# Load order, bias row, zero matmuls and engine orders of a two-layer graph kernel on eight cores

## What was changed

The head weights are loaded ahead of x of batches 2 and 3, the bias row behind the first layer's weights. There are 18 zero matmuls in place of 14. TensorE's list has `gathered(0)` straight behind the adjacency, and `turn_w(0)` and `turn_w(1)` ahead of the neighbour products. The lists of the four computing engines are written anew from beginning to end (the same calls, some on another engine), with their PSUM banks, the order of the heads in the second layer and the explicit waits between TensorE's calls. GpSimd has 55 calls instead of 50: nine of the sixteen `normalise` of the heads instead of six, and the low parts of h of batch 2, of the first half of the head weights and of the hidden layer of units 0 and 1. VectorE gives up 18 calls and takes 14 others, among them `features2_high` of three batches, `setup_bias` and `x_plus_bias(0)`. Excerpts:

```diff
             load_first()
             load_adjacency()
-            load_first_bias()
             load_wij(0)
             load_wij(1)
+            load_first_bias()
             load(1)
-            load(2)
-            load(3)
             load_a_heads()
             load_head(0)
             load_head(1)
             load_head(2)
             load_head(3)
+            load(2)
+            load(3)
             load_layer2()
...
-            warm_up(14, 0)
+            warm_up(18, 0)
             turn_adjacency()
+            gathered(0)
+            pe.wait_ge(degrees, 2)
             turn_h1(0)
-            pe.wait_ge(degrees, 2)
             spread_bias()
-            gathered(0)
             own_products(0)
-            neighbour_products(0)
             turn_w(0)
             turn_w(1)
-            turn_h1(1)
-            gathered(1)
-            turn_w(2)
-            turn_w(3)
+            neighbour_products(0)
             pe.wait_ge(deg_b_ready, 2)
             head_rows(0)
+            turn_w(2)
             head_rows(1)
+            pe.wait_ge(x1_ready, 1)
+            turn_w(3)
+            turn_h1(1)
             head_rows(2)
             head_rows(3)
+            gathered(1)
+            turn_columns()
+            turn_h2(0)
...
-            affine_1(0, 1)
             affine_1(0, 0)
+            adjacency_high()
+            h1_high(0)
             setup_degrees()
-            h1_high(0)
             wij_high(0)
+            aht_high(0)
             h1t_high(0)
             wij_high(1)
-            aht_high(0)
-            setup_bias()
+            affine_1(1, 0)
+            wv_high(0)
+            keep_wt(0)
+            keep_wt(1)
             affine_1(1, 1)
...
             statistics_1(0)
             shift_1(0)
+            affine_1(0, 1)
             adjacency_full()
-            adjacency_high()
             adjacency_low()
+            h1_low(0)
             own_scaled(0)
-            h1_low(0)
...
```

More of the change, by code:

```diff
@@ L122, in gnn_block_kernel @@
         BANK_AD = 0
[L123 to L139, removed]
+        BANK_BIAS = 2
+        BANK_WT = [0, 4, 5, 3]
+        BANK_COLUMNS = 2
+        BANK_HEADROWS = 2
+        BANK_H1T = [0, 6, 1, 0]
+        BANK_AH = [1, 3, 0, 1]
+        BANK_X1 = [3, 6, 1, 5]
+        BANK_H2T = [7, 4, 5, 1]
+        BANK_L2 = [2, 6, 4, 0]
+        BANK_OT = [4, 7, 7, 0, 1]
+        BANK_FF = [1, 2, 5, 4, 5]
+        BANK_Y = [7, 6, 7, 2, 3]
+        BANK_WH = [[4, 0, 6, 2], [2, 6, 2, 2], [6, 0, 6, 2]]
+        BANK_ROWS = [[3, 2, 0, 5], [2, 7, 5, 0], [4, 4, 1, 4]]
+        BANK_PT = [[3, 0, 5, 6, 0], [4, 1, 1, 0, 0], [4, 4, 5, 2, 0], [2, 4, 0, 6, 0], [5, 7, 7, 4, 2]]
+        BANK_PV = [[4, 5, 4, 0, 0], [3, 1, 1, 1, 0], [6, 4, 5, 6, 0], [5, 0, 0, 3, 0], [4, 1, 7, 3, 6]]
+        HEAD_ORDER = [[3, 2, 1, 0], [0, 1, 2, 3], [0, 2, 1, 3], [0, 1, 3, 2]]
         def tiles(k):
@@ L402, in _ @@
             wij_low(0)
+            place_a(0)
+            rstd_1(1)
+            place_a(1)
+            place_a(2)
             wij_low(1)
[L404 to L407, removed]
+            place_a(3)
+            wv_low(0)
+            rstd_2(0)
             h1_low(1)
-            place_a(2)
             rstd_1(2)
-            place_a(3)
+            x_plus_bias(1)
             rstd_1(3)
-            x_plus_bias(1)
-            rstd_2(0)
+            h1_low(2)
             rstd_2(1)
+            h1_low(3)
             x_plus_bias(2)
-            h1_low(3)
-            normalise(2, 0)
+            rstd_2(2)
+            normalise(0, 0)
+            normalise(1, 0)
             x_plus_bias(3)
-            normalise(3, 0)
-            normalise(1, 0)
             wo_low(1)
             wo_low(0)
-            rstd_2(2)
+            x1_plus_beta(0)
+            rstd_2(3)
+            normalise(2, 1)
+            normalise(0, 1)
             pt_low(2, 1)
-            rstd_2(3)
             w1_low()
-            normalise(0, 2)
             ht_low(2, 1)
+            w2_low()
+            normalise(3, 2)
+            normalise(0, 3)
+            x1_plus_beta(1)
             out_plus_b2(0)
-            w2_low()
-            x1_plus_beta(0)
-            x1_plus_beta(1)
             ht_low(0, 2)
+            hidden_low(0)
             normalise(1, 3)
+            x1_plus_beta(2)
             rstd_3(0)
             normalise(3, 3)
-            x1_plus_beta(2)
+            x1_plus_beta(3)
+            normalise(2, 3)
             out_plus_b2(1)
             pt_low(4, 2)
+            hidden_low(1)
             rstd_3(1)
             out_plus_b2(2)
-            x1_plus_beta(3)
             out_plus_b2(3)
@@ L446, in _ @@
             rstd_3(2)
-            hidden_low(4)
             rstd_3(3)
@@ L662, in _ @@
             features(0, 0)
+            gathered(2)
+            rows_of(1, 0)
+            rows_of(0, 0)
             pe.wait_ge(x1_ready, 2)
-            features(1, 0)
-            rows_of(0, 0)
+            features(2, 0)
             pe.wait_ge(h1t_lo, 3)
[L667 to L670, removed]
             own_products(2)
-            pe.wait_ge(z_ready[1], 1)
-            gathered(3)
-            pe.wait_ge(wh_lo[1], 1)
@@ L675, in _ @@
-            turn_h2(1)
             neighbour_products(2)
             turn_h1(3)
+            pe.wait_ge(z_ready[0], 1)
+            features(1, 0)
+            pe.wait_ge(x1_ready, 3)
+            gathered(3)
             pe.wait_ge(wh_lo[0], 1)
+            turn_h2(1)
+            own_products(3)
+            pe.wait_ge(aht_lo, 4)
             features(0, 1)
-            own_products(3)
-            rows_of(1, 1)
-            pe.wait_ge(aht_lo, 4)
             turn_p(2, 0)
             neighbour_products(3)
-            pe.wait_ge(x1_ready, 3)
+            pe.wait_ge(wh_lo[1], 1)
@@ L686, in _ @@
             rows_of(0, 1)
-            pe.wait_ge(wh_lo[2], 1)
-            turn_p(3, 0)
[L689 to L694, removed]
+            turn_p(0, 0)
+            pe.wait_ge(pt_lo[2], 1)
+            turn_p(1, 0)
+            head_out(2, 0)
+            rows_of(1, 1)
+            pe.wait_ge(z_ready[0], 2)
+            turn_p(3, 0)
+            pe.wait_ge(pt_lo[1], 1)
@@ L695, in _ @@
+            head_out(0, 0)
             head_out(1, 0)
-            pe.wait_ge(pt_lo[0], 1)
-            head_out(0, 0)
             pe.wait_ge(x1_ready, 4)
+            head_out(3, 0)
+            pe.wait_ge(hh_ready[2], 1)
             features(1, 1)
+            pe.wait_ge(wh_lo[0], 2)
+            features(2, 1)
+            pe.wait_ge(hh_ready[3], 1)
+            turn_h2(2)
             pe.wait_ge(hh_ready[1], 1)
-            head_out(3, 0)
+            layer2(3, 0)
+            pe.wait_ge(wh_lo[1], 2)
@@ L715, in _ @@
-            rows_of(0, 2)
-            turn_p(2, 1)
             layer2(1, 0)
-            layer2(3, 0)
             pe.wait_ge(pt_hi[2], 2)
-            rows_of(1, 2)
-            pe.wait_ge(pt_lo[0], 2)
             turn_p(3, 1)
             pe.wait_ge(z_ready[0], 3)
+            turn_p(0, 1)
+            layer2(0, 0)
+            pe.wait_ge(pt_lo[1], 2)
+            head_out(1, 1)
+            pe.wait_ge(z_ready[1], 3)
             head_out(0, 1)
-            pe.wait_ge(pt_lo[1], 2)
+            pe.wait_ge(pt_lo[3], 2)
@@ L726, in _ @@
+            rows_of(2, 0)
+            head_out(3, 1)
+            pe.wait_ge(z_ready[2], 1)
             head_out(2, 1)
-            pe.wait_ge(z_ready[1], 3)
-            rows_of(2, 0)
             pe.wait_ge(w2h_lo, 1)
-            head_out(1, 1)
-            head_out(3, 1)
-            pe.wait_ge(hh_ready[2], 2)
             features(1, 2)
+            pe.wait_ge(hh_ready[0], 2)
+            turn_p(0, 2)
+            pe.wait_ge(wh_lo[0], 3)
+            features(2, 2)
             pe.wait_ge(hh_ready[1], 2)
@@ L735, in _ @@
             turn_h2(3)
-            pe.wait_ge(hh_ready[0], 2)
-            features(2, 2)
+            pe.wait_ge(hh_ready[2], 2)
+            head_out(0, 2)
+            pe.wait_ge(wh_lo[1], 3)
+            features(0, 3)
+            turn_p(4, 0)
+            pe.wait_ge(wh_lo[2], 3)
+            layer2(0, 1)
+            turn_p(1, 2)
             pe.wait_ge(hh_ready[3], 2)
-            turn_p(4, 0)
-            pe.wait_ge(wh_lo[1], 3)
+            rows_of(1, 3)
+            pe.wait_ge(pt_lo[4], 1)
@@ L741, in _ @@
+            rows_of(0, 3)
             layer2(1, 1)
[L742 to L748, removed]
+            pe.wait_ge(hh_ready[0], 3)
+            head_out(4, 0)
+            pe.wait_ge(pt_lo[1], 3)
+            head_out(1, 2)
+            pe.wait_ge(z_ready[0], 4)
+            turn_p(2, 2)
             layer2(2, 1)
             pe.wait_ge(z_ready[1], 4)
-            turn_p(1, 2)
@@ L767, in _ @@
             pe.wait_ge(pt_lo[2], 3)
-            ffn_hidden(0)
             head_out(2, 2)
             pe.wait_ge(wh_lo[0], 4)
+            features(1, 3)
+            pe.wait_ge(ot_lo, 1)
+            rows_of(2, 1)
+            pe.wait_ge(hh_ready[1], 3)
+            ffn_hidden(0)
```

(334 more changed lines are left out.)

190 lines of the change are left out of this document (59 added, 131 removed).

## What the kernel has to compute

```python
h = relu(layernorm(x))                       # x: (32, 256, 256), adj: (256, 256)
mi, mj = h @ Wi.T, h @ Wj.T
x = x + deg * (mi + b) + adj @ mj            # deg = adj.sum(axis=1)
h = relu(layernorm(x))
# graph attention, 4 heads
Wh = h @ W_heads[k]
e = leaky(f1[:, None] + f2[None, :]); e = where(adj > 0, e, -1e9)
hh_k = elu(softmax(e) @ Wh)                  # f1, f2 = Wh @ a
# second attention layer on the four heads side by side, one head
out = elu(attention(concat(hh_k), W_out, a_out))
y = relu(out @ w1 + b1) @ w2 + b2 + out
x = x + layernorm(y) * gamma + beta
```

## Where the time went without the edit

| | before |
|---|---|
| median of 3 runs | 155.68 us (154.67 to 156.56) |
| profiled execution, its own time | 155.98 us |
| span of its slowest core (core 1) | 154.1 us |
| spans of the eight cores | 150.3 to 154.1 us |
| TensorE busy | 141.9 us, 92% |
| VectorE busy | 131.1 us, 85% |
| ScalarE busy | 114.9 us, 75% |
| GpSimd busy | 50.8 us, 33% |

### One profiled run, no edit

The page is one execution under the profiler, slowest core; times in us unless marked ns, Lnnn a source line. Parts: engine busy times, 40 slices in busy tenths (PEclk is TensorE's granted clock), DMA queues, the critical chain, the costliest instruction groups (busy, mean ns, idle before and its releaser), DMA issues. The chain is left out here.

```text
span 154.1 us, 3398 instructions; the slowest of 8 cores (150.3 to 154.1 us)
## 1 busy us (share of the span) xinstructions
PE 141.9 (92%) x1050; PEld 131.2 (85%) x1050; DVE 131.1 (85%) x395; ACT 114.9 (75%) x274; POOL 50.8 (33%) x59
## 2 busy tenths in 40 slices
PE   6859999999999999999999999989899999869940
PEld 2339976999999999999999999989899999848820
DVE  1554989899979999998898799889996999979984
ACT  3272798797997999977999998779947695075520
POOL 2135690008047920007002305930243103630532
PEclk9965999999999999999999999999999999999997
DMA  4899971000000000000000000000100000010022
GB/s 102 194 236 328 258 175 43 2 0 4 0 0 0 6 0 0 2 0 4 0 0 9 0 0 0 4 2 0 43 25 6 0 0 0 4 68 0 0 70 70
DMA packets 6708, 6.39 MB, mean 41 GB/s; under 512 B 801, under 2 KB 6562, under 8 KB 6690
## 3 DMA queue, kind: packets, MB, share of 16 engines
q1 hardware_dynamic: 6690, 6.17, 14.8%
HBM read 5.12 MB, written 1.05 MB: 40 GB/s over the span
## 5 line engine op out<-in xcount | busy, mean ns | idle before, releaser
L970 ACT ACTIVATE p_all<-z_all,negm 128x256 f32<-128x256 f32 x40 | 19.9, 504 | 2.0 <-DVE negm L1412 1.9
L959 ACT ACTIVATE z_all<-z_all,f 128x256 f32<-128x256 f32 x40 | 17.7, 504 | 2.9 <-DVE m L1402 2.8
L1402 DVE CUSTOM_DVE_ANT_0 z_all<-bank,mask 128x256 f32<-128x256 f32 x40 | 14.7, 418 | 2.3 <-PE bank L573 1.5
L384 POOL TENSOR_TENSOR p_all<-p_all,rinv 128x512 f32<-128x512 f32 x6 | 6.2, 1041 | 23.6 <-DVE rinv L1428 23.6
L611 PE MATMUL bank<-wo_hi,ht_hi 128*128 128x258 f32 x64 | 13.5, 293 | 0.0
L463 PE MATMUL bank<-pt_hi,wh_hi 128*128 128x256 f32 x64 | 13.4, 290 | 0.0
L611 PE MATMUL bank<-wo_lo,ht_hi 128*128 128x258 f32 x64 | 12.9, 283 | 0.0
L463 PE MATMUL bank<-pt_hi,wh_lo 128*128 128x256 f32 x64 | 12.7, 279 | 0.0
L1255 DVE TENSOR_TENSOR pt_lo<-bank,pt_hi 128x512 fp32r<-128x512 f32 (+1 forms) x19 | 12.1, 656 | 0.0
L473 PE MATMUL bank<-ident,p_all 128*128 128x128 f32 x80 | 11.6, 274 | 0.6 <-ACT p_all L970 0.6
L463 PE MATMUL bank<-wv_hi,h2t_hi 128*128 128x344 f32 x48 | 11.9, 329 | 0.0
(11 more groups left out here) (162 smaller groups left out, 440.7 us busy)
## 6 DMA issues: line engine op xcount, KB each, us to landing
z_all<-in_L_gnn_W_heads_dram SPq DMA_DIRECT2D x4, 256.0 KB, 7.5
hh_all<-in_L_gnn_W_out_dram SPq DMA_DIRECT2D x1, 1024.0 KB, 9.5
x_all<-in_x_dram SPq DMA_DIRECT2D x3, 256.0 KB, 7.2
out_dram<-x_all SPq DMA_DIRECT2D x3, 256.0 KB, 2.2
wij<-in_L_gnn_W_t_dram SPq DMA_DIRECT2D x2, 256.0 KB, 5.1
y_yg<-in_L_gnn_w_dram SPq DMA_DIRECT2D x2, 256.0 KB, 7.5
x_all<-in_x_dram SPq DMA_DIRECT2D x2, 128.0 KB, 2.5
p_all<-in_adj_t_dram SPq DMA_DIRECT2D x1, 256.0 KB, 4.8
```

The lines of the kernel that those rows point to most:

```text
L384: nc.gpsimd.tensor_tensor(p[h], p[h], rinv[h][:, b].broadcast_to([P, NT, N]), ALU.mult).then_inc(pn_ready[h], 1)
L959: nc.scalar.activation(z[h][:, i, :], z[h][:, i, :], ACT.Prelu, bias=f1, alpha=SLOPE).then_inc(leaky_ready[h], 1)
L970: last = nc.scalar.activation(p[h][:, i, :], z[h][:, i, :], ACT.Exp, bias=m, accum_out=rsum[h][:, b, i, :])
L1402: last = nc.vector.tensor_tensor_reduce(z[h][:, i, :], tiles(BANK_ROWS[k][b])[:, h % 2, :], mask[:, i, :], 1.0, -3e38, ALU.add, ALU.max, m ...
```

## Forecast, written ahead of the run

TensorE was taken to set the pace, with the clearest loss in the first 20 us. 155.7 - 3.0 (start) + 0.7 (later orders) = 153.4 us, range 150.3 to 156.6.

## Measured

New time over old: 0.972, so faster.

The changed kernel takes 151.27 us (median of 4 runs, 150.9 to 151.5) against 155.84 us before (154.67 to 156.56). The ratio is 0.972 (95% interval 0.964 to 0.980), a gain of 4.6 us where 2.3 us were forecast. Runs in which one die ran slower than the other at a lower clock are left out of medians, ratios and averages, except with TensorE's first calls put back, where the falls of the clock that this text is about set the dies apart and all four runs count.

What follows compares the result with a forecast made beforehand.

Steps and rivals of the forecast that it cites:

- the half clock between 9.3 and 16.2 us: TensorE's start, after the adjacency is turned: clock 0.50 to 0.52, costing about 2.2 us from 11.5 to 16.2 us.
- `gathered(0)` behind the adjacency: TensorE's start: first gathered product, at 11.50 us before, moves straight behind the adjacency, giving work before the clock falls.
- The four additional zero matmuls: Ahead of the adjacency on TensorE: at most 1.7 us, at 0.43 us each, estimated end 8.3 us.
- the second low part of wij: Start: done only at 12.99 us, so neighbour products, first at 16.45 us before, can hardly start ahead of 12.5 us.
- the earlier head weights: TensorE's start: their transposes fill the hole before the neighbour products; no separate size given.
- the charge of 0.7 us for the orders behind 20 us: Behind 20 us: same work, more on GpSimd at 1.0 to 1.3 us against VectorE's 0.7; net loss 0.7 us.
- the tail is unchanged: End of the kernel: moments, rstd, output and store were taken as unchanged.
- a term that was real: The start, before 20 us: a gain of 3.0 us.
- the second term: Orders behind 20 us, with more work on GpSimd: a net loss of 0.7 us.

## Afterwards

### Why the prediction was right in its direction and half the size

The changed kernel is 4.6 us faster (151.27 us against 155.84 us). Two things together make that, as the spans and granted clocks of all cores show. First, about 2.3 us on every core: cores that keep TensorE's clock (mean granted clock 0.985 or more) took 151.1 us before and 148.8 us after. At 95 us they had issued no more instructions than before; the lead is made between 95 and 110 us and after 130 us, by the new orders. Second, about 2.1 us on the slowest core: before, 64 of 104 core spans showed a lowered clock and the slowest of a run averaged 153.8 us; after, none of 32 is longer than 149.6 us, and the slowest averaged 149.4 us.

- That the half clock between 9.3 and 16.2 us was the clearest loss, worth 3.0 us with what follows: right for the core whose trace was read. From the turned hs to the first neighbour product it took 7.1 us, and a core that kept its clock 4.1 us, a difference of 3.0 us. But it was read as a loss of the kernel, and it was one of three cores of eight that fell there. A core that had kept its clock gained nothing in the first 95 us, and what the slowest core gained beyond such a core was 2.1 us. Filling the idle stretch with seven zero matmuls, and nothing else, lowered the old kernel by 0.7 us (ratio 0.996) and its slowest span by 1.3 us.
- That `gathered(0)` behind the adjacency gives TensorE work before the clock falls: right. In the changed kernel with 14 zero matmuls, moving `gathered(0)` back behind the turned hs and the bias row raised the time from 151.35 us to 157.43 us; its clock-keeping cores took 150.6 us and its slowest 155.6 us. The four additional zero matmuls, charged with up to 1.7 us, neither cost nor gave anything (151.35 us with 14, 151.27 us with 18).
- That the second low part of wij would bound the neighbour products at 12.5 us or later, and that the earlier head weights fill the hole: right, they started at 13.9 us. That is earlier than on the core that was read (16.45 us) and later than on one that kept its clock before (12.32 us). What the load order is worth depends on the lists: put back in the changed kernel it cost 2.7 us, and put alone into the kernel before it cost 0.7%. In each, one engine's list has a call ahead that waits for a load now landing later (`a_heads` on GpSimd, x of batch 2 on VectorE).
- The step that failed is the charge of 0.7 us for the orders behind 20 us, reasoned from GpSimd's 1.0 to 1.3 us against 0.7 us for the same work. The runs show a gain of about 2.3 us there. GpSimd's busy time did rise from 50.8 to 58.7 us, but the length of its operations did not decide the outcome. In the old orders two GpSimd additions and a low part (one operation each on 128x512 elements) ran beside VectorE's sums and bounds of batch 3's scores, and these tiny steps took 0.69 and 1.21 us instead of 0.16 us; ScalarE's exponentials waited, and TensorE on such a core was busy 7.2 of the 8 us from 98 to 106 us, where the changed kernel's was busy all 8. Moving those two additions alone, in the kernel before, gave 1.1 us (1.3 us on clock-keeping cores). Over the whole trace, VectorE steps that take at least 0.1 us more than the median of their like and end with a GpSimd operation lose 3.3 to 3.8 us in 7 steps on clock-keeping cores before, 1.9 us in 5 steps with the two additions moved, and 1.0 us in 4 steps on the changed kernel's slowest core.
- That the tail is unchanged: wrong by a little, and to the other side. From TensorE's last instruction to the end of the span it is 5.0 us before on every core and 5.7 to 6.0 us after. On the slowest cores, 2.1 us before and 2.9 us after lie between VectorE's last step and the end. What lengthens that was not tried.

The forecast had the direction from a term that was real, and missed half of the gain because the second term, at 0.7 us, had the wrong sign.

The Trainium skill, "SBUF — State Buffer", section "SBUF: two separate sides", says that a VectorE operation with two SBUF inputs and a GpSimd operation reading SBUF exclude each other for a whole instruction. By that rule, the trace agrees: each of the two steps reads two operands (the second reads the same one twice), and they end 0.02 to 0.03 us after the GpSimd operation (95.59 after 95.56 us, 96.83 after 96.81 us).

Open: of the 2.3 us on every core, 1.3 us are shown by moving the two additions; which of the other new orders gives the rest, after 130 us above all, was not tried. Nor was a kernel with only the new orders of the later part, as one list can't be exchanged without the others. How the 2.1 us on the slowest core divide between the clock and the landing of loads is settled only in part: on the one pair of cores compared it is 3.0 us of clock and 1.2 us of later operands, and filling the idle stretch took 1.3 us off the slowest span but left the falls near 134 us, which the kernel before has too.

### What to carry to other kernels

On eight cores, look at the span and the granted clock of every core before pricing a stall seen in one: a fall of the clock that strikes some of the cores sets the time of the slowest, and here useful work put into the idle stretch ahead of it was the cure. Look for VectorE steps of a few columns that take several times their like and end when a GpSimd operation ends, and move that GpSimd operation to where VectorE feeds nobody in a hurry. A load order and the lists of the engines are one change: each alone can be a loss.

### What the runs showed of the hardware that was not expected

- The clock of identical programs differs between the cores of one execution. After the same 1.67 us of TensorE idleness (from the turned adjacency to the turned hs), core 1 of the kernel before was at 0.50 from 9.3 us on, and core 6 stayed at 1.00. The Trainium skill, "TensorE: Matmul & The Clock Gate", Part 1, says that the number of first matmuls at the low rate varies from run to run of one kernel. The trace shows such a spread for a fall in mid-kernel too, and between cores: 0.50 on core 1 and 1.00 on core 6 from 9.3 to 11.5 us, with one program and in one execution.
- The clock also fell late, and that cost less than an early fall. In the old kernel with the idle stretch filled, three cores of the profiled run were at 0.57 to 0.66 from 134 to 138 us; cores with their mean clock averaged 152.3 us, 1.0 us more than the others. The early half clock cost 3.0 us on the core that had it longest.
- A VectorE step on 128x8 elements took 1.21 us beside a GpSimd operation on 128x512, 7 times its like.
